# Layer 2 of a three-layer decoder: the softmax is divided by its row sums after the product with V instead of before

## The diff under test

The exponentials are transposed as they are. The reciprocals of a unit's four tiles are taken in one VectorE instruction; TensorE transposes each of the four columns, broadcast to 128 x 128, into a bank of the ring (`r`), ScalarE copies that bank to `rB`, and VectorE multiplies by it when it takes the unit's output from PSUM. ScalarE's four multiplications are gone. The slot of `r` lies between `("p", s, 4)` and `("s", s + 2, 1)`.

```diff
         step = [("q", s + 2, 0), ("pv", s - 1, 1), ("s", s + 1, 2), ("s", s + 1, 3), ("x", s, 0), ("p", s, 0), ("pv", s - 1, 2),
                 ("p", s, 1), ("pv", s - 1, 3), ("p", s, 2), ("pv", s - 1, 4), ("p", s, 3), ("s", s + 2, 0), ("p", s, 4),
-                ("s", s + 2, 1), ("pv", s, 0)]
+                ("r", s, 0), ("s", s + 2, 1), ("pv", s, 0)]
...
-            slots = [o for o in order if o[0] in "xqpy"]
+            slots = [o for o in order if o[0] in "xqpry"]
...
                             elif was == "q":
                                 pe.wait_ge(q_lo, v + 1)
+                            elif was == "r":
+                                pe.wait_ge(r_copied, v + 1)
...
                     def transpose_p(u, j):
...
-                        pe.wait_ge(norm_done, score_tile(u + 1, 0))
+                        pe.wait_ge(exp_done, score_tile(u + 1, 0))
...
+                    def spread_reciprocals(u, _):
+                        bank = take("r", u, 0)
+                        pe.wait_ge(rinv_done, u + 1)
+                        for t in range(TPC):
+                            n = score_tile(u, t) % NS
+                            last = nc.tensor.transpose(bank[:, t * P:(t + 1) * P], rinv[:, n:n + 1].to_broadcast([P, P]), ident[:, :])
+                        last.then_inc(r_ps, 1)
...
-                    def normalise_p(u, t):
...
-                        nc.scalar.activation(prob[:, u % 2 * TPC + t, :], prob[:, u % 2 * TPC + t, :], ACT.Copy,
-                                             scale=rinv[:, n % NS:n % NS + 1]).then_inc(norm_done, 1)
+                    def reciprocals_out(u):
...
+                        act.wait_ge(r_ps, u + 1)
+                        if u >= 2:
+                            act.wait_ge(o_done, u - 1)
+                        nc.scalar.activation(rB[:, u % 2, :], ring[at["r", u, 0] % RING][:, :], ACT.Copy).then_inc(r_copied, 1)
...
                         p_high(s_ - 2, 2)
-                        normalise_p(s_ - 1, 1)
                         p_high(s_ - 2, 3)
-                        normalise_p(s_ - 1, 2)
-                        normalise_p(s_ - 1, 3)
                         exps(s_, 0)
                         exps(s_, 1)
                         p_high(s_ - 2, 4)
+                        reciprocals_out(s_ - 2)
                         q_high(s_ + 1)
                         next_x_high(s_ - 1)
-                        normalise_p(s_, 0)
                         p_high(s_ - 1, 0)
...
-                        nc.vector.tensor_copy(outT[:, u % OUT_RING, :], psO[:, :]).then_inc(o_done, 1)
+                        dve.wait_ge(r_copied, u + 1)
+                        nc.vector.tensor_tensor(outT[:, u % OUT_RING, :], psO[:, :], rB[:, u % 2, :], ALU.mult).then_inc(o_done, 1)
...
                     for s_ in range(-2, UNITS + 2):
-                        invert_sum(s_, 1)
                         p_low(s_ - 1, 1)
-                        invert_sum(s_, 2)
-                        invert_sum(s_, 3)
+                        invert_sums(s_)
                         head_out(s_ - 2)
                         p_low(s_ - 1, 2)
                         row_max(s_ + 1, 0)
                         row_max(s_ + 1, 1)
-                        invert_sum(s_ + 1, 0)
                         p_low(s_ - 1, 3)
                         p_low(s_ - 1, 4)
```

More of the change, by code:

```diff
@@ L713, in layer2 @@
             outT = s.sb("outT", [P, OUT_RING, CHUNK])
+            rB = s.sb("rB", [P, 2, CHUNK])
             y = xn
-            NS = CHUNKS * H2 * TPC
+            NS = 4 * TPC
             nmax = s.sb("nmax", [P, NS])
@@ L729, in layer2 @@
             q_ps, q_hi, q_lo = s.sem("q_ps"), s.sem("q_hi"), s.sem("q_lo")
-            s_ps, max_done, exp_done, rinv_done, norm_done = (
-                s.sem(n) for n in ("s_ps", "max_done", "exp_done", "rinv_done", "norm_done"))
+            s_ps, max_done, exp_done, rinv_done, r_ps, r_copied = (
+                s.sem(n) for n in ("s_ps", "max_done", "exp_done", "rinv_done", "r_ps", "r_copied"))
             x_ps, x_hi, x_lo = s.sem("x_ps"), s.sem("x_hi"), s.sem("x_lo")
@@ L868, in _ @@
                     for what, u, part in order:
-                        {"x": transpose_x, "q": project_q, "s": scores, "p": transpose_p, "pv": weighted,
+                        {"x": transpose_x, "q": project_q, "s": scores, "p": transpose_p, "pv": weighted, "r": spread_reciprocals,
                          "y": project_out}[what](u, part)
@@ L883, in exps @@
                                              accum_out=rsum[:, n % NS:n % NS + 1]).then_inc(exp_done, 1)
-                    def normalise_p(u, t):
+                    def reciprocals_out(u):
                         if not 0 <= u < UNITS:
                             return
-                        n = score_tile(u, t)
-                        act.wait_ge(rinv_done, n + 1)
-                        nc.scalar.activation(prob[:, u % 2 * TPC + t, :], prob[:, u % 2 * TPC + t, :], ACT.Copy,
-                                             scale=rinv[:, n % NS:n % NS + 1]).then_inc(norm_done, 1)
+                        act.wait_ge(r_ps, u + 1)
+                        if u >= 2:
+                            act.wait_ge(o_done, u - 1)
+                        nc.scalar.activation(rB[:, u % 2, :], ring[at["r", u, 0] % RING][:, :], ACT.Copy).then_inc(r_copied, 1)
                     def p_high(u, j):
@@ L956, in chunk_out, with invert_sums @@
                             layer_norm(u // H2 - 1)
-                    def invert_sum(u, t):
+                    def invert_sums(u):
                         if not 0 <= u < UNITS:
                             return
-                        n = score_tile(u, t)
-                        dve.wait_ge(exp_done, n + 1)
-                        nc.vector.reciprocal(rinv[:, n % NS:n % NS + 1], rsum[:, n % NS:n % NS + 1]).then_inc(rinv_done, 1)
+                        n = score_tile(u, 0) % NS
+                        dve.wait_ge(exp_done, score_tile(u + 1, 0))
+                        if u * TPC >= NS:
+                            dve.wait_ge(r_ps, u - NS // TPC + 1)
+                        nc.vector.reciprocal(rinv[:, n:n + TPC], rsum[:, n:n + TPC]).then_inc(rinv_done, 1)
                     def p_low(u, j):
```

## What the kernel has to compute

```python
def _L0_xattn_ref(x, context, Wq, Wk, Wv, Wout, bout):
    # _split_heads: (b, n, 8*128) -> (8, b*n, 128)
    qh = _split_heads(jnp.einsum('bnq,qi->bni', x, Wq))
    kh = _split_heads(jnp.einsum('bmc,ci->bmi', context, Wk))
    vh = _split_heads(jnp.einsum('bmc,ci->bmi', context, Wv))
    sim = jnp.einsum('hid,hjd->hij', qh, kh) * SCALE
    mean = jnp.mean(sim, axis=-1, keepdims=True)
    sim = (sim - mean) * ATTN_MATRIX_SCALE + mean
    attn = jax.nn.softmax(sim, axis=-1)
    out = jnp.einsum('hij,hjd->hid', attn, vh)
    ...
    return jnp.einsum('bni,iq->bnq', out, Wout) + bout
# x = _layernorm(x + _L0_xattn_ref(x, ...))
```

## Baseline

| | us |
|---|---|
| median of three runs | 2448.67 |
| the profiled execution's own time | 2442.84 |
| its span | 2441.1 |
| TensorE busy in the span | 2124.1 |
| VectorE busy | 1514.0 |
| ScalarE busy | 1124.7 |
| ScalarE multiplying by the reciprocals (L890), 256 tiles | 203.7 |
| stretch in which L848, the transpositions of probabilities, runs | 434.8 to 1195.2 |

### One profiled run, no edit

One profiled execution on the slowest core, in us unless ns is written; L12 is line 12 of the kernel. 1 busy time (PEld: TensorE's weight loads), 2 busy tenths in 40 slices (PEclk: granted clock), 3 DMA queues, 4 the chain that ended last, 5 costly groups with the idle time before them and its releaser, 6 DMA issues. The chain is left out here.

```text
span 2441.1 us, 35507 instructions
## 1 busy us (share of the span) xinstructions
PE 2124.1 (87%) x12532; PEld 1556.0 (64%) x12532; DVE 1514.0 (62%) x3313; ACT 1124.7 (46%) x1996; POOL 326.8 (13%) x418
## 2 busy tenths in 40 slices
PE   8677777999999999999845989889889999388888
PEld 6566664888888888888742444444444443277777
DVE  1666564777677676776524556646656675357777
ACT  0333322877677786777420545445445545200000
POOL 0000100000000000000060020320140020223343
PEclk9788888999999999999965899899979989788888
DMA  4011103000000000000033211223121310211110
GB/s 134 35 52 52 52 21 93 10 1 18 1 18 18 1 18 1 10 10 1 18 71 59 39 25 29 45 43 52 29 61 27 53 27 19 92 40 47 52 52 17
DMA packets 72048, 88.11 MB, mean 36 GB/s; under 512 B 15128, under 2 KB 62816, under 8 KB 71648
## 3 DMA queue, kind: packets, MB, share of 16 engines
q1 hardware_dynamic: 70768, 85.47, 14.0%
q10 hardware_dynamic: 1136, 0.73, 0.1%
HBM read 43.96 MB, written 16.78 MB: 25 GB/s over the span
## 5 line engine op out<-in xcount | busy, mean ns | idle before, releaser
L1660 DVE TENSOR_REDUCE soft_mx<-soft_bank 128x1 f32<-128x512 f32 (+3 forms) x640 | 377.5, 632 | 174.2 <-PE soft_bank L1434 135.1
L1570 ACT ACTIVATE soft_pT<-soft_psS 128x1024 f32<-128x1024 f32 (+3 forms) x384 | 307.2, 812 | 232.2 <-PE soft_psS L1461 180.5
L970 DVE TENSOR_TENSOR attn_pT<-attn_ring,attn_pT 128x512 fp32r<-128x512 f32 (+1 forms) x320 | 218.7, 684 | 134.0 <-ACT attn_pT L900 133.9
L900 ACT ACTIVATE attn_pT<-attn_ring 128x512 fp32r<-128x512 f32 (+1 forms) x320 | 194.3, 607 | 135.6 <-PE attn_ring L848 68.6
L948 DVE TENSOR_REDUCE attn_nmax<-attn_psS 128x1 f32<-128x616 f32 x256 | 203.8, 797 | 53.3 <-PE attn_psS L83 51.6
L1426 PE MATMUL soft_bank<-keep_ks,soft_qs 48*128 48x512 f32 (+3 forms) x768 | 167.8, 456 | 71.0 <-DVE soft_mx L1660 54.0
L890 ACT ACTIVATE attn_prob<-attn_prob,attn_rinv 128x616 f32<-128x616 f32 x256 | 203.7, 831 | 0.0
L881 ACT ACTIVATE attn_prob<-attn_psS,attn_nmax 128x616 f32<-128x616 f32 x256 | 200.2, 786 | 4.0 <-DVE attn_nmax L948 3.4
L1426 PEld LDWEIGHTS soft_bank<-keep_ks,soft_qs 48*128 48x128 f32 x768 | 77.0, 200 | 192.4 <-DVE soft_mx L1660 121.7
L848 PE MATMUL attn_ring<-keep_ident,attn_prob 128*128 128x128 f32 (+1 forms) x1280 | 191.2, 272 | 1.0 <-DVE attn_pT L970 0.6
L1474 PE MATMUL soft_psO<-soft_pT,keep_V 128*32 128x512 f32 (+3 forms) x1536 | 179.6, 543 | 0.0
(11 more groups left out here) (278 smaller groups left out, 4362.9 us busy)
## 6 DMA issues: line engine op xcount, KB each, us to landing
soft_qs<-soft_qk SPq DMA_DIRECT2D x192, 64.0 KB, 2.3
keep_ks<-soft_qk SPq DMA_DIRECT2D x192, 64.0 KB, 2.4
keep_xT<-in_xT SPq DMA_DIRECT2D x5, 1024.0 KB, 6.2
keep_xs<-in_x SPq DMA_DIRECT2D x5, 1024.0 KB, 5.4
keep_xs<-x_layer SPq DMA_DIRECT2D x5, 1024.0 KB, 6.1
keep_x1s<-x_attended SPq DMA_DIRECT2D x5, 1024.0 KB, 5.5
keep_xns<-x_layer SPq DMA_DIRECT2D x5, 1024.0 KB, 7.9
fold_x_all<-in_x SPq DMA_DIRECT2D x4, 1024.0 KB, 13.3
```

Source lines behind the costliest of these rows:

```text
L900: nc.scalar.activation(pT[0][0:rows, g % PT_RING, :], ring[at["p", u, j] % RING][0:rows, :], ACT.Copy).then_inc(p_hi, 1)
L970: nc.vector.tensor_tensor(pT[1][0:rows, g % PT_RING, :], ring[at["p", u, j] % RING][0:rows, :], pT[0][0:rows, g % PT_RING, :].bitcast(F32) ...
L1570: nc.scalar.activation(pT[:, (2 * u + z) % 4, :, 0:wd], psS[z][:, :, 0:wd], ACT.Exp, scale=SCALE3).then_inc(exp_done, 1)
L1660: nc.vector.tensor_reduce(heads, bank[at[name] % RING3][:, 0:len(zs) * wd].rearrange("p (z w) -> p z w", w=wd), X, ALU.max).then_inc(dve_r ...
```

## A guess before measuring

The prediction took TensorE to bound layer 2. Transpositions of 28 us and bank waits of 135 us made 163 us more, for 2612 us, range 2545 to 2655 us.

## Measured

Run time went up by 6.9%.

| | before | after |
|---|---|---|
| median of four runs each, us | 2450.21 | 2615.2 |
| lowest to highest, us | 2437.07 to 2454.08 | 2604.43 to 2621.06 |
| ratio, 95% interval | | 1.0687 (1.066 to 1.0715) |
| span of the profiled execution, us | 2441.1 | 2619.3 |
| TensorE, VectorE, ScalarE busy, us | 2124.1, 1514.0, 1124.7 | 2192.6, 1500.0, 998.3 |

A ratio with its interval is estimated apart from the two medians and can differ from their quotient by 0.1 or 0.2%.

A forecast was written before the change was run, and what follows sets the result against it.

The forecast's parts named there:

- TensorE bounds the kernel there: In layer 2, TensorE was taken as the bound: busy 100 us of 100 at full clock, ScalarE 75, VectorE 71.
- ScalarE's four multiplications buy nothing: In layer 2, the four ScalarE multiplications taken away per unit are off the path and should buy nothing.
- the strongest way to the other side: TensorE's full rows hide waits for ScalarE, freed of some 3.3 us a unit: 2450 us; within 1% had chance 0.05.
- Four transpositions a unit at 0.44 us: On TensorE in layer 2, the added transpositions cost 64 x 0.44 = 28 us.
- A wait of 1.1 us before q in 36 units without an output projection: q takes block 3's bank, read only behind the second score tile's maximum: 36 x 1.1 us.
- 3.4 us in each of the 28 units with an output projection: Output projection waits for block 3's bank, 1.8 us, then q for block 4's, 1.6 us: 28 x 3.4 us.
- the second chain: Behind an output projection, q waits 1.6 us for block 4, copied only once the product of block 0 has ended.
- The sum of the waits: On TensorE in layer 2, waits before q and output projections: 36 x 1.1 + 28 x 3.4 = 135 us.
- the waits may cost TensorE some clock: With the waits, TensorE may lose some granted clock, which pulls the upper end of the range; no separate size given.

## Afterwards

### Why the prediction was right

**The cause.** In each unit the transposed probabilities pass through a ring of three PSUM banks as five blocks, 0 to 4; a bank is free once VectorE has taken the block's low part from it. The same ring serves the projection of q and, in 28 of the 64 units, an output projection. The change costs 165 us, 2450.2 to 2615.2 us, mainly because its new slot in this ring makes TensorE wait before 89 projections, 61 of q and 28 of the output, for a block that VectorE reads too late. With the slot kept and nothing put in it, the kernel took 2584.45 us beside 2448.31, 136 us more. The rest is the time of the new transpositions: with these alone, written to a bank outside the ring, it took 2470.47 us, 22 us more (19 to 36 us by its interval). In the stretch of layer 2's attention the empty slot cost 133.5 us and the transpositions 26.8 us, of the whole change's 160.8 us, so the two parts are all but 0.5 us of it.

**That TensorE bounds the kernel there, and that ScalarE's four multiplications buy nothing**: right. With them taken away and nothing added the kernel took 2447.6 us, a ratio of 1.0007 (0.9992 to 1.0023), though ScalarE's busy time in this stretch fell from 75 to 54 us of 100. So the strongest way to the other side, that TensorE's full rows hid waits for ScalarE, was not there. The multiplications were 203.7 us in 64 units, 3.2 us a unit and not the 3.3 that the prediction gave for this rival; nothing hung on it.

**Four transpositions a unit at 0.44 us, 28 us in all**: right in size, 0.42 us and 26.8 us by the stretch. The rows of the new transpositions have a median of 273 ns, but four of them added 0.42 us and not 1.1, because rows overlap and the distance between starts is what a full TensorE pays. The section "PE-mode transpose" of the Trainium skill's page "TensorE: Matmul & The Clock Gate" gives about 275 ns for a 128x128 transposition in one kernel's context. The trace agrees on this duration.

**A wait of 1.1 us before q in 36 units without an output projection**: right in mechanism and size, with three units too many. The slot gave q the bank of block 3. The timeline shows a loss of 1.07 us, with VectorE running from the maximum of the second score tile straight into block 3's low part ahead of it. The trace has 61 waits of q, 28 of them behind an output projection, so 33 are of this kind: the last three units have no projection of q behind them. With that low part moved ahead of the second maximum, which serves the output projections too, the whole change took 2528.97 us, 86 us less, where 84 was expected; this took nothing from the second maximum, as the low part fell into time in which VectorE had been idle.

**3.4 us in each of the 28 units with an output projection, 1.8 before it and 1.6 before q**: right in mechanism and nearly in sum, 3.48 us, with the halves a little off. In the second chain ScalarE may copy block 4 only once the product of block 0 has ended, VectorE takes the low part behind that, and q, which now owns block 4's bank, comes last. q started 1.64 us after it was due and lost another 0.1 us until its matmuls ran at their usual distance, 1.74 us: the 1.6 had left out the way from one engine to the next and the start of the stalled pipeline. The wait before the output projection was put at 1.8 us from the ends of rows and is 1.74 us too: 48.7 us of idle time before its weight loads in 28 units. With the output projection put behind the product, so that its 3.6 us cover this chain, and block 3's low part first, the stretch shrank from 838.1 to 788.5 us, another 49.6 us or 1.77 us a unit, and TensorE was busy 100 us of 100 again.

**The sum of the waits, 36 x 1.1 + 28 x 3.4 = 135 us**, stands against 133.5 us measured. 33 x 1.07 + 28 x 3.48 gives 132.7 us. The three units too many and the slightly short 3.4 us pull in opposite directions, so a part of the close agreement is luck.

**That the waits may cost TensorE some clock**: this did not come about. It widened the range upward, not the sum. The granted clock stayed at 1.00 from 450 to 1350 us with TensorE idle 11 to 14 us of every 100.

Nothing in the chain of waits or in the busy shares of before showed the cost; it was found by writing down who owns each bank. Before, q of a unit without an output projection took the bank of block 2; in a unit with one, the output projection took block 2's and q block 3's; each had been read in time. One slot more in each round moved every request by one owner, to block 3 in the first case and to blocks 3 and 4 in the second, whose readers stood behind other work. The timeline shows the result in TensorE's rows: a gap of 1.49 us before the output projection and one of 1.47 us before q, which recur in the 28 units with an output projection. The section on optimization strategy in the Trainium skill's page "Perfetto Trace Analysis" says that the same gap, repeated on the engine that should be saturated, can mean that there is not enough SBUF or PSUM for the next tile. That is what this trace looks like. Here the count of banks could stay as it was, though; the order of the reader and of the projection was enough to close the gaps. Whether a fourth bank would have done it too was not tried.

### What to carry to other kernels

A slot added to a shared ring of buffers can cost little by its own work and much by its shift: here an empty slot cost 133.5 us and the work put in it 26.8 us. Write out, for every later user, whose buffer it now takes and when the reader of that buffer is through by the fixed program orders, and compare with when the user was due. Where the engine that bounds the kernel loses time there, look first for idle time of the late reader (here VectorE's, between two maxima) or for a long piece of work that can be moved over the chain, before changing the work itself. Work taken from an engine off the path is worth nothing by itself, so moving it to the engine that is full is a loss even when it is less work: 126 us off ScalarE here, against some 27 us on TensorE, was a loss before any wait.

### What the runs showed of the hardware

TensorE's granted clock did not fall with these short waits: with 89 waits of up to 1.9 us in some 900 us, and 86 to 89 us busy of 100, it stayed at 1.00, its upper level of 2.4 GHz. A transposition whose input is one column broadcast to 128 is no dearer than one of a full tile: its weight load took 137 ns and its matmul 273 ns, against 140 and 272 for the probabilities. VectorE's product of the PSUM bank with a tile of SBUF (128x512) took 692 ns where the plain copy had taken 689, so the division itself costs nothing measurable at that place.
